# Waits for earlier landings ahead of each of GpSimd's indirect scatters, in a kernel with two mixture-of-experts layers

## What was changed

Each scatter to `sorted_x` and to `rows_in` now waits, on GpSimd, until the scatter two before it in the same table has landed: even and odd scatters have a semaphore each, and the wait names the previous one of the same parity. Each scatter to `rows_out` waits until the one four before it has landed. The semaphores by group of tiles (`sent0` to `sent3`, `rows0` to `rows3`) are gone, and the loads wait for the last landing of each parity.

```diff
             for i in range(NT):
                 for k in range(2):
+                    q.wait_ge(f"sent{k}", i - 1)
                     e.indirect_dma_start(
                         out=DX, out_offset=bass.IndirectOffsetOnAxis(ap=SLOT[:, k, i:i + 1], axis=0),
-                        in_=XNA[:, i, :], in_offset=None).then_inc(*q.land(f"sent{i // 4}", i, k))
+                        in_=XNA[:, i, :], in_offset=None).then_inc(*q.land(f"sent{k}", i))
...
                 for r in range(lo, hi):
                     i, j = GB[g] + r // TOPK, r % TOPK
+                    if i or j > 1:
+                        q.wait_ge(f"rows{j % 2}", i if j > 1 else i - 1, (j - 2) % TOPK)
                     e.indirect_dma_start(
                         out=DX1, out_offset=bass.IndirectOffsetOnAxis(ap=SLOT1[:, i, j:j + 1], axis=0),
-                        in_=XR[:, i, :], in_offset=None).then_inc(*q.land(f"rows{g}", i, j))
+                        in_=XR[:, i, :], in_offset=None).then_inc(*q.land(f"rows{j % 2}", i, j))
...
                     for b in (2 * r, 2 * r + 1):
+                        q.wait_ge(f"yb{(b - 4) % 16}", b - 4)
                         e.indirect_dma_start(
                             out=DY1, out_offset=bass.IndirectOffsetOnAxis(ap=DST[:, b:b + 1], axis=0),
                             in_=YB[b // 8 % 2][:, b % 8, :], in_offset=None).then_inc(*q.land(f"yb{b % 16}", b))
...
-                    for g in range(NG):
-                        q.wait_ge(f"sent{g}", 4 * g + 3, 1)
+                    for k in range(2):
+                        q.wait_ge(f"sent{k}", NT - 1)
...
-                for g in range(NR):
-                    q.wait_ge(f"rows{g}", GB[g + 1] - 1, TOPK - 1)
+                for j in range(2):
+                    q.wait_ge(f"rows{j}", NT - 1, TOPK - 2 + j)
```

## The program it belongs to

```python
x = x + attention(ctx, layernorm(x), mask, b)             # 8 heads of 32
h = layernorm(x)                                          # experts: 8, top 2, width 704
logits = h @ gate_w
top_v, top_i = top_k(logits, 2); p = softmax(top_v)
x = x + sum_k p[k] * (silu(h @ Wg[e]) * (h @ Wu[e])) @ Wd[e] + silu(h @ Sg) * (h @ Su) @ Sd
x = x + depool(rmsnorm(layernorm(x)) @ W_in + b_in, scan(rmsnorm(ctx)), mask)
h = layernorm(x)                                          # experts: 32, top 6, width 128
idx, w = grouped_top_k(sigmoid(h @ gate_w.T) + e_bias)    # 8 groups, 4 kept, 6 experts
x = x + sum_j w[j] * relu(h @ up[e].T)**2 @ down[e].T + relu(h @ shared_up.T)**2 @ shared_down.T
```

## The kernel as it stood

| what | value |
|---|---|
| median of 3 runs | 777.78 us (776.01 to 779.33) |
| the profiled execution | 776.85 us, its span 775.0 us |
| busy: TensorE, VectorE, ScalarE, GpSimd | 88%, 54%, 36%, 40% of the span |
| granted TensorE clock, mean | 0.958 |
| chain that ended last, by engine | PE 60%, DVE 18%, DMA 7%, issue 6%, POOL 4% |
| chain, line L1930 on POOL | 3% |
| queue q0 (GpSimd's), q1 (SyncE's) | 13.1% and 57.4% of the 16 DMA engines' span |
| `rows_in` scatters, 96 | 94.1 us busy, 981 ns each |

### Profiler output for the unedited kernel

One profiled execution on the slowest core, in us unless ns is written; L12 is line 12 of the kernel. 1 busy time (PEld: TensorE's weight loads), 2 busy tenths in 40 slices (PEclk: granted clock), 3 DMA queues, 4 the chain that ended last, 5 costly groups with the idle time before them and its releaser, 6 DMA issues.

```text
span 775.0 us, 14153 instructions
## 1 busy us (share of the span) xinstructions
PE 681.2 (88%) x4526; PEld 605.3 (78%) x4526; DVE 414.8 (54%) x1615; ACT 276.5 (36%) x620; POOL 308.3 (40%) x322
## 2 busy tenths in 40 slices
PE   3866888999999999999999988978996999989835
PEld 2655677899999999999999977856564999978723
DVE  3898947423332333444684366466612666677823
ACT  2545733222112121123222322124331677767610
POOL 2323410770001010100066306444774477777770
PEclk9799966999999999999999999989999999999989
DMA  8999998327776676855597754154687778798976
GB/s 259 392 325 267 258 256 226 108 106 241 242 225 223 224 234 212 285 186 176 181 317 270 270 171 156 71 201 158 202 256 225 249 232 256 226 336 276 358 256 243
DMA packets 93535, 181.23 MB, mean 234 GB/s; under 512 B 9857, under 2 KB 54998, under 8 KB 93182
## 3 DMA queue, kind: packets, MB, share of 16 engines
q1 hardware_dynamic: 78048, 138.67, 57.4%
q0 software_dynamic: 13344, 38.68, 13.1%
q10 hardware_dynamic: 2046, 2.71, 1.1%
HBM read 134.07 MB, written 65.62 MB: 258 GB/s over the span
## 4 chain that ended last, share of the span: by engine, by line
PE 60%; DVE 18%; DMA 7%; issue 6%; POOL 4%; ACT 2%; SPq 1%; DVEq 1%; POOLq 0%; ACTq 0%
PE PB L618 19%; PE PB L655 12%; PE PB L632 5%; PE PB L825 4%; PE PB L816 4%; POOL rows_out L1930 3%; PE PB L763 3%; DMA MEM<-rows_out 2%; PE PB L777 2%; DMA X<-in_x 2%; PE PB L684 2%; PE PB L804 2%; PE PB L600 1%; DMA MEM<-sorted_y 1%; DVE M L1265 1%
## 5 line engine op out<-in xcount | busy, mean ns | idle before, releaser
L618 PE MATMUL PB<-XT,MEM 128*128 128x128 f32 x1584 | 185.6, 276 | 0.3 <-issue 0.3
L618 PEld LDWEIGHTS PB<-XT,MEM 128*128 128x128 f32 x1584 | 181.5, 192 | 0.7 <-issue 0.5
L1882 POOL DMA_INDIRECT sorted_y<-WK x36 | 34.5, 959 | 244.2 <-DVE WK L1470 243.3
L1891 POOL DMA_INDIRECT rows_in<-MEM x96 | 94.1, 981 | 44.0 <-issue 27.6
L655 PE MATMUL PB<-MEM,WK 128*128 x432 | 99.7, 380 | 3.0 <-DVE MEM L1646 1.6
L655 PEld LDWEIGHTS PB<-MEM,WK 128*128 128x128 f32 x432 | 79.3, 190 | 13.0 <-issue 3.6
L939 ACT ACTIVATE XT<-PB 128x256 f32<-128x256 f32 x52 | 19.8, 382 | 142.3 <-PE PB L600 142.3
L1930 POOL DMA_INDIRECT rows_out<-WS,MEM x58 | 57.1, 985 | 33.5 <-ACT WS L1045 16.2
L825 PE MATMUL PB<-MEM,WK 128*128 x228 | 59.8, 385 | 8.6 <-DVE WK L1823 8.6
L1930 POOL DMA_INDIRECT rows_out<-MEM x56 | 54.8, 979 | 17.1 <-issue 15.2
L948 ACT ACTIVATE WK<-PB 128x640 f32<-128x640 f32 x36 | 25.3, 703 | 83.1 <-PE PB L618 83.1
(11 more groups left out here) (280 smaller groups left out, 1212.8 us busy)
## 6 DMA issues: line engine op xcount, KB each, us to landing
MEM<-in_w SPq DMA_DIRECT2D x36, 896.0 KB, 7.1
rows_in<-in_consts SPq DMA_DIRECT2D x32, 600.0 KB, 11.9
MEM<-in_w SPq DMA_DIRECT2D x36, 512.0 KB, 4.1
MEM<-rows_in SPq DMA_DIRECT2D x58, 300.0 KB, 3.3
MEM<-rows_out SPq DMA_DIRECT2D x16, 768.0 KB, 7.5
MEM<-in_w SPq DMA_DIRECT2D x32, 256.0 KB, 3.3
MEM<-in_w SPq DMA_DIRECT2D x2, 3072.0 KB, 19.1
sorted_x<-MEM SPq DMA_DIRECT2D x1, 5070.0 KB, 40.0
```

Of the source, the lines that this page charges most:

```text
L618: t = e.matmul(o[:, to:to + P], UPW[m][i % (3 - m)][:, k, c * P:(c + 1) * P], XT[:, n % 2, k, :], start=(k == 0), stop=(k == 1))
L1882: e.indirect_dma_start(out=DY, out_offset=bass.IndirectOffsetOnAxis(ap=DEST[:, i:i + 1], axis=0), in_=YS[:, i % 2, :], in_offset=None).the ...
L1891: e.indirect_dma_start(out=DX1, out_offset=bass.IndirectOffsetOnAxis(ap=SLOT1[:, i, j:j + 1], axis=0), in_=XR[:, i, :], in_offset=None).th ...
```

## On the chip

The edit cost 5.9% of the run time.

The changed kernel takes 820.12 us (median of 10 runs, 817.49 to 827.41) where the kernel before, in 10 runs, takes 774.95 us: a ratio of 1.0591, 95% interval 1.0554 to 1.0628, or 45 us slower. The profiled execution took 823.23 us, its span is 821.4 us.

What follows compares the result with a forecast made beforehand. TensorE was taken to bound the kernel nearly everywhere, but the scatters between the two expert layers. Terms 8 + 2 + 1, about 11 us slower, a little off for overlapping waits, gave 787 us; 776 to 803 us, 8 times in 10.

Steps and rivals of the forecast that it cites:

- the sum's terms: 8 us for the last scatters to rows_in, 2 us among the blocks, 1 us for rows_out: about 11 us slower.
- the last 48 scatters to `rows_in`: Between the expert layers: 8 to 10 of the last 24 unsent at about 590 us, last landing 7 to 9 us later.
- the double buffer of results: First layer's blocks: five scatters take 9 to 11 us per 7.7 us block; buffer absorbs most lag, 2 us on path.
- the scatters to `rows_out`: They land in 4.1 us, under 5.06 us for issuing four; only the longest, 7.4 us, cost something, 1 us in all.
- those to `sorted_x`: Scatters to sorted_x land in 2.5 us, so they keep their pace; no cost in the sum.
- the forecast's own spacing: Last group's scatters to rows_in: 1.65 to 1.85 us apart, from landings of 3.3 to 3.7 us with two in flight.
- The forecast's way to 776 us: Strongest opposing case: long landings are only the scatters' own queue; each lands in 2.5 us, pace stays 1.27 us.
- The rival: From the experiments, not the prediction: every added wait costs GpSimd a restart; rows_in's 96 of 242 waits about 18 us.

## Review

### Why the prediction was wrong

The forecast was 787 us, within 776 to 803 us, from 774.95 us of the kernel before; the measured time is 820.12 us. The direction was right, and each of the four places was named, but three of the sum's terms were far too small and the fourth was taken as nothing. Four steps failed: the last 48 scatters to `rows_in` were charged for their last 24 only; the double buffer of results was trusted with the lag among the blocks; the scatters to `rows_out` were judged by their median landing over the whole span; and those to `sorted_x` were charged nothing.

The main cause of the 45 us is the depth of the waits. GpSimd issues a scatter every 1.27 us at its fastest, so a wait for the landing two back leaves 2.53 us, about the shortest landing there is (2.4 us), and a wait for the landing four back leaves 5.06 us, less than the long landings under load. Whatever a landing takes beyond that is lost while GpSimd issues without a pause, as no later scatter can follow sooner than 1.27 us. With the waits of the 96 scatters to `rows_in` alone the kernel took 27.2 us more; with the same scatters waiting for the landing four back, it took 775.76 us for 775.88 us. With the waits of the 114 scatters to `rows_out` alone it took 14.0 us more; eight back, 775.70 us for 774.90 us.

Term by term:

- **The last 48 scatters to `rows_in`, forecast 8 us, measured 23.9 us by themselves (19.7 us in the stage up to the first load, in the profiled execution).** The forecast counted 8 to 10 of the last 24 scatters as unsent when TensorE's work ends, which leaves the 24 ahead of them at their old pace (and its own spacing gives 6 to 8, not 8 to 10). They did not keep it: in the changed kernel the first 24 took 42.4 us for 30.4 us, and the other 24 ended 39.0 us after their first for 29.1 us. GpSimd passed from the one group to the other without a pause before the change (the 25th of the 48 started 1.34 us after the 24th), so nothing hides what the first 24 lose. An estimate from the forecast's own spacing, 1.75 us from 531 us on for all 48, leaves 14 unsent at 590 us and, at 1.3 us for each of these, puts the last start about 18 us later. The spacing itself lay in the range that the forecast gave, 1.65 to 1.85 us: it was 1.73 us. That was luck, as two errors cancelled. The landings were shorter than the 3.3 to 3.7 us supposed, a median of 2.9 us in the changed kernel, and the spacing is not half of the median landing, which would be 1.45 us. Half the typical landing is only the least that the spacing can be; the real one adds the 0.3 us of restart and the excess of each long landing. The forecast's way to 776 us, that the long landings were largely the scatters' own queue, was partly true of the landings and did not save the pace.
- **The scatters among the blocks, forecast 2 us, since the double buffer of results would absorb the lag; measured 8.9 us in the stage up to the last 48 with only the scatters to `rows_in` waiting, about 4 us by the medians of two kernels.** The forecast put 9 to 11 us for five scatters, but half of the landing of 5.3 us that it read, five times, is 13 us. The results' scatter to `sorted_y` stands behind five waiting scatters in GpSimd's order. In the changed kernel it came every 11 to 16 us in this stretch, where it had been 7.6 us, once 12 us. Two buffers did not cover that, as the waits of VectorE show, of the changed kernel, 390 to 480 us (what waited, for what: us in all, times, longest us):

```profile
DVE WK L1470 <- DMA sorted_y<-WK: 18.2, 3, 7.4
DVE X L1533 <- PE PB L685: 5.4, 2, 4.7
```

  VectorE stood still for 18.2 us until a result buffer was free, where this wait is absent before the change. This part and the last 48 together are the 27.2 us of the 96 scatters.
- **The scatters to `rows_out`, forecast 1 us, measured 14.0 us.** The forecast set a median landing of 4.1 us over the whole span against 5.06 us. But for the last 42 of them in the kernel before, from 700 us on, where GpSimd issues without a break, it is 6.0 us, in the line view of before:

```profile
L1930 POOL DMA_INDIRECT rows_out<-MEM x24: 956/960/1183, 699.9 to 750.5; - x24
...
DMA to landing us min/median/max: 2.6/6.0/7.4
```

  And GpSimd had no slack to lose here: its 114 scatters started 1.29 us apart over the whole 145.4 us before the change, hardly more than its least of 1.27 us, and the loads behind the last of them end the kernel.
- **The scatters to `sorted_x`, forecast to keep their pace, measured 2.2 us.** They land in a median of 2.5 us, which looked like under 2.53 us. With the restart two of them take about 2.72 us, and the 32 end 7.6 us later; most of that was slack ahead of the first block, and 2.2 us was not.

The rival, that every wait costs something whatever it waits for, does not hold: with the deeper waits nearly as many waits stand in the program and both intervals lie within half a per cent.

The clock that TensorE was granted fell too, a mean of 0.922 in the changed kernel's profiled execution for 0.958 before. Behind the last 48 scatters it is no cause of the loss. With only these waiting, TensorE had no work from 598 to 608 us and was granted 0.50 there, the level of 1.2 GHz; from the first load of `rows_in` on its mean was 0.93, where it was 0.96 before the change, and yet that stage took 178.1 us for 178.5 us. With only the scatters to `rows_out` waiting the mean in that stage was 0.89. GpSimd's waits for landings, less its ordinary gaps, are 14.4 us there and account for the 14.0 us; that the clock took no part in them is not shown.

The Trainium skill, page "DMA: Bandwidth & Descriptors", section "Anatomy of one DMA — SWDGE (gpsimd) path", states a nearly constant cost of about 2.0 us for a DMA issued from GpSimd, most of it the wait for the confirmation of the last write, plus the bytes at 436 GB/s. For a scatter of 128 rows of 1200 bytes that is an estimate of 2.35 us. This case's traces agree for the shortest landings, 2.4 us; under load they show medians of 2.9 to 6.0 us, and it is those that the waits met.

### What to carry to other kernels

A wait for the n-th DMA back holds the issuing engine whenever a landing takes longer than n times the issue spacing. So compare that product with the long landings of that very stretch, not with their median over the span: here two and four were too few, and four and eight cost nothing. Where the issuing engine already runs at its least spacing, it cannot make good what a late landing costs, so half the median landing is the least that the spacing can be and no estimate of it, and the loss of every scatter in an unbroken row counts, not only of the last ones. Where the engine has pauses, and other scatters stand between, a few held waits can vanish: with the landing four back, the 24 scatters to `rows_in` among the blocks had a median landing of 5.5 us, over the 5.06 us, and the kernel was no slower. Then look at what else stands in that engine's order behind the wait: here a double buffer covered a scatter of results every 7.6 us, and not one every 11 to 16 us.

### What the runs showed of the hardware

A scatter landed sooner with fewer in flight beside it. For the last 48 scatters to `rows_in` the median landing was 3.6 us with no waits, 3.5 us with at most four in flight, and 2.7 to 3.0 us with at most two. The pace went the other way, 1.27 us, 1.29 us and 1.73 to 1.81 us. The load of the DMA engines fell with it, from 219 GB/s in this stretch before the change to 170 GB/s after, and no run separates the two. From a landing to the start of the scatter that waited for it the chain of the changed kernel shows 0.28 to 0.30 us among the scatters to `sorted_x`, the same as the gap between two scatters without a wait. That fits the runs with deeper waits, in which a wait that was already met cost nothing that could be measured.
